# Fused pre-norm layer: second rows' transfers ahead of the block layout, one item per join gap, fewer warming products

## The edit

SyncE sends the rows of chunks 0 and 1 before it lays out the blocks of group (0, 1). ScalarE makes the rows (2, 0) before it copies the keys (1, 1). In the joins the weight products, transposes and alpha and beta products move by a gap or so; three alpha and beta products move behind the vnew or state products. The three `spin` calls go from 7, 5 and 14 products to 1, 1 and 5. On VectorE `lengths` comes after the weights' bounds, and step 3 of the layer norm before `gates_in(1)`.

```diff
@@ -369,11 +369,12 @@
                 sp.dma_start(wkt[h][:, :, :], rk_hbm[TILES * h:TILES * h + TILES, n * P - 1:n * P + P - 1, :].rearrange("t p d -> p t d")
                              ).then_inc(att[h]["rows_in"], 16)
 
-            for h in range(H):
-                keep_rows(0, h)
+            for n in range(2):
+                for h in range(H):
+                    keep_rows(n, h)
             lay_out(0, 1)
             sp.wait_ge(xtd_zero, 1)
-            for n in range(1, N):
+            for n in range(2, N):
                 for h in range(H):
                     keep_rows(n, h)
             bring_back(0, 1)
@@ -729,9 +730,9 @@
             for h in range(H):
                 read_keys(1, h)
             keep_rkT(1, 0)
+            read_keys(2, 0)
             keep_rkT(1, 1)
-            for h in range(H):
-                read_keys(2, h)
+            read_keys(2, 1)
             keep_rkT(2, 0)
             att_xt(0, 0, ATT_FIRST[0])
             read_keys(3, 0)
@@ -1261,11 +1262,11 @@
                 if (k, part) == (4, 0):
                     att_intra(0, 1, ATT_FIRST[1])
                 if (k, part) == (4, 1):
+                    weight_bounds()
+                if (k, part) == (5, 0):
+                    weight_tops()
+                if (k, part) == (5, 1):
                     lengths(1)
-                if (k, part) == (5, 0):
-                    weight_bounds()
-                if (k, part) == (5, 1):
-                    weight_tops()
                 if (k, part) == (6, 0):
                     weight_scales()
 
@@ -1300,9 +1301,9 @@
             dve.tensor_tensor(xg(0, 0)[:, 2:4, :], tl(ATT_FIRST[1][1])[:, 2:4, :], xg(0, 0)[:, 2:4, :], ALU.add).then_inc(att[0]["x1"], 1)
             for u in range(3):
                 prep_at(u, 0, 0, range(2, TILES))
+            prep_at(3, 0, 0)
             gates_in(1)
-            for u in range(3, 5):
-                prep_at(u, 0, 0)
+            prep_at(4, 0, 0)
             log_decay_parts(1)
             prep_at(6, 0, 0)
             att_s(0, 0, ATT_FIRST[0][1])
@@ -1626,7 +1627,7 @@
             for h in range(H):
                 pe.wait_ge(att[h]["wkx"], 1)
                 att_gq(0, h, ATT_FIRST[h])
-            spin(7)
+            spin(1)
             pe.wait_ge(consts, 1)
 
             for h in range(H):
@@ -1637,7 +1638,7 @@
             for h in range(H):
                 att_v(0, h, ATT_FIRST[h])
             decay_sums(0)
-            spin(5)
+            spin(1)
 
             def weight_gram(w, lo, hi):
 
@@ -1663,24 +1664,26 @@
 
                 if k == 1:
                     att_keys(0, part)
-                if k in (2, 3, 4):
-                    q = 2 * (k - 2) + part
-                    weight_gram(q // 3, (0, 11, 22)[q % 3], (11, 22, UNITS)[q % 3])
+                if k == 2:
+                    weight_gram(0, part * UNITS // 2, (part + 1) * UNITS // 2)
+                if (k, part) == (3, 0):
+                    weight_gram(1, 0, 11)
+                if (k, part) == (3, 1):
+                    weight_gram(1, 11, 22)
                 if (k, part) == (4, 0):
+                    weight_gram(1, 22, UNITS)
+                if (k, part) == (4, 1):
                     turn_rk(1, 0)
-                if (k, part) == (4, 1):
+                if (k, part) == (5, 0):
                     turn_rk(1, 1)
-                if (k, part) == (5, 0):
+                    weight_tops()
+                if (k, part) == (5, 1):
                     turn_rk(2, 0)
-                if (k, part) == (5, 1):
+                    weight_spread()
+                if (k, part) == (6, 0):
                     alpha_beta(1, 0)
-                    weight_tops()
-                if (k, part) == (6, 0):
-                    alpha_beta(1, 1)
-                    weight_spread()
                 if (k, part) == (6, 1):
                     turn_rk(2, 1)
-                    alpha_beta(2, 0)
 
             for k in range(1, LEVELS):
                 att_t(0, 0, ATT_FIRST[0], k)
@@ -1694,8 +1697,8 @@
                 ins = pe.matmul(tl((0, JOINED)[i // 2])[:, i, :], XT[0][:, i, :], V[0][:, i, :], start=True, stop=True)
                 if i % 2:
                     ins.then_inc(att[0]["VN_ps" if i // 2 else "VN0"], 1)
+            alpha_beta(1, 1)
             turn_rk(3, 0)
-            alpha_beta(2, 1)
             for i in range(TILES):
                 if i % 2 == 0:
                     pe.wait_ge(att[0]["vnew" if i // 2 else "vnew0"], 1)
@@ -1704,10 +1707,12 @@
                 if i % 2:
                     ins.then_inc(att[0]["O_ps" if i // 2 else "O0"], 1)
             att_sn(0, 0, ATT_FIRST[0][1])
+            alpha_beta(2, 0)
+            alpha_beta(2, 1)
             turn_rk(3, 1)
             alpha_beta(3, 0)
             alpha_beta(3, 1)
-            spin(14, 0)
+            spin(5, 0)
             pe.wait_ge(small_scaled, 2)
             prep_at(5, 0, 0)
             decay_sums(1)
```

## What the kernel has to compute

```python
# attention, per sequence; chunks i of C tokens
rk = x / max(norm(x), 1e-12); wk = shift(rk, 1)          # keys are the rows before
v = x @ W_write.T; beta = sigmoid(x @ W_beta.T)
log_decay = -exp(A_log) * softplus(x @ W_alpha.T + dt_bias)
M = tril(-(beta*wk) @ wk.T * L_mask, -1)
A = solve_triangular(eye - M, eye, lower=True, unit_diagonal=True)
intra = tril(rk @ wk.T * L_mask, -1)
def step(S, ...):                                        # scan over the chunks
    v_new = A @ (beta*v) - A @ (beta*wk*decay_exp) @ S
    o = (rk*decay_exp) @ S + intra @ v_new
    S = chunk_end_decay * S + (wk*tail_decay).T @ v_new
x = x + o @ W_read.T                                     # x here: layernorm(x); plus an outer residual
# feed-forward on layernorm(x)
gate = softmax(x @ Wr + br) * (kept by top-p 0.8)
x = x + sum_e gate[e] * (relu(x @ W1[e] + b1[e]) @ W2[e] + b2[e])
```

## Where the time went without the edit

| | |
|---|---|
| median of 3 runs | 522.88 us |
| lowest and highest | 521.13 and 524.23 us |
| profiled execution, own time | 520.65 us |
| profiled execution, span | 518.8 us |
| TensorE granted clock, mean | 0.98 |
| TensorE busy | 492.9 us, 95% |
| VectorE, ScalarE, GpSimd busy | 428.6, 415.6, 211.0 us |
| first product of slot 0 | 74.46 us |

### Profiler output for the unedited kernel

How to read it: one execution, slowest core, us unless ns; L and a number is a source line. 1 busy time by engine, 2 the same in 40 slices (tenths; PEclk the granted TensorE clock), 3 DMA queues, 4 the chain that set the end, 5 groups by cost and what they waited for, 6 DMA issues and landing times.

```text
span 518.8 us, 13634 instructions
## 1 busy us (share of the span) xinstructions
PE 492.9 (95%) x5063; PEld 384.1 (74%) x5063; DVE 428.6 (83%) x1219; ACT 415.6 (80%) x776; POOL 211.0 (41%) x496
## 2 busy tenths in 40 slices
PE   7986998897999999999999999999998999999997
PEld 6886975775777778767877777777876787676775
DVE  5783479888898988888997898898888887888776
ACT  2463579887797888879887889788888988799994
POOL 7003860588038811884078704881188300000000
PEclk9798699999999999999999999999999999999999
DMA  7914110100201001000100020100100000000000
GB/s 196 307 47 120 30 51 5 44 22 1 57 3 42 2 18 42 21 23 12 47 22 21 7 52 1 43 3 16 42 22 1 12 2 21 1 3 2 21 1 22
DMA packets 32734, 18.26 MB, mean 35 GB/s; under 512 B 9884, under 2 KB 30748, under 8 KB 32668
## 3 DMA queue, kind: packets, MB, share of 16 engines
q1 hardware_dynamic: 32224, 17.19, 12.4%
q10 hardware_dynamic: 444, 0.20, 0.1%
HBM read 12.27 MB, written 5.12 MB: 34 GB/s over the span
## 4 chain that ended last, share of the span: by engine, by line
PE 70%; DVE 19%; issue 5%; ACT 3%; DMA 2%; SPq 0%; DVEq 0%; ACTq 0%
PE bank L1581 25%; PE bank L1598 24%; DVE hp L1203 6%; DVE x_all L1180 2%; ACT hp L678 2%; PE bank L1380 2%; PE bank L1350 2%; PE bank L1337 2%; PE bank L1502 2%; DVE rk L1086 2%; PE bank L1482 1%; PE bank L1475 1%; PE bank L1495 1%; PE bank L1488 1%; PE bank L1406 1%
## 5 line engine op out<-in xcount | busy, mean ns | idle before, releaser
L1581 PEld LDWEIGHTS bank<-w2p,hp 128*128 128x128 f16 x3072 | 190.3, 98 | 75.4 <-issue 13.2
L1581 PE MATMUL bank<-w2p,hp 128*128 128x128 f16 x3072 | 212.5, 219 | 10.2 <-DVE x_all L1180 8.0
L1203 DVE TENSOR_TENSOR hp<-w1f,hp 128x512 f16<-128x512 f32 x256 | 178.5, 697 | 44.0 <-ACT hp L678 41.3
L674 ACT ACTIVATE w1f<-bank,b1s 128x512 f32<-128x512 f32 x256 | 176.8, 691 | 46.9 <-PE bank L1598 35.0
L1598 PE MATMUL bank<-xp,w1p 128*128 128x512 f16 x768 | 207.6, 379 | 1.5 <-ACT hp L678 1.3
L678 ACT ACTIVATE hp<-bank,b1s 128x512 f16<-128x512 f32 x256 | 176.0, 688 | 0.0
L503 POOL TENSOR_TENSOR Yb<-Yb,Yt 128x120 f32<-128x120 f32 (+14 forms) x210 | 89.1, 424 | 16.5
L1598 PEld LDWEIGHTS bank<-xp,w1p 128*128 128x128 f16 x768 | 66.6, 98 | 37.9 <-ACT hp L678 3.8
L501 POOL TENSOR_TENSOR Yt<-Zb,Yb 128x120 f32<-128x120 f32 (+14 forms) x210 | 83.6, 398 | 16.4
L1180 DVE SCALAR_TENSOR_TENSOR x_all<-bank,gates,x_all 128x128 f32<-128x128 f32 x256 | 87.2, 343 | 1.4 <-PE bank L1581 0.7
L475 POOL TENSOR_TENSOR x_all<-Qs,x_all 128x512 f32<-128x512 f32 x6 | 8.4, 1399 | 127.0 <-ACT x_all L552 127.0
(11 more groups left out here) (242 smaller groups left out, 566.8 us busy)
## 6 DMA issues: line engine op xcount, KB each, us to landing
Zb<-lt_blocks SPq DMA_DIRECT2D x7, 512.0 KB, 4.5
x_all<-in_L_attn_out_dram SPq DMA_DIRECT2D x4, 512.0 KB, 5.8
w1f<-in_L_ffn_W_dram SPq DMA_DIRECT2D x1, 2048.0 KB, 10.7
w2f<-in_L_ffn_W_dram SPq DMA_DIRECT2D x8, 256.0 KB, 6.9
rk_rows<-rk SPq DMA_DIRECT2D x8, 256.0 KB, 2.4
out_dram<-x_all SPq DMA_DIRECT2D x7, 256.0 KB, 2.3
wkt<-rk_rows SPq DMA_DIRECT2D x6, 256.0 KB, 2.7
lt_blocks<-LT SPq DMA_DIRECT2D x28, 16.0 KB, 1.5
```

The costliest lines, as they stand in the source:

```text
L674: act.activation(hf[u % 2], bank[UP[u % 2]][:, :], ACT.Relu, bias=b1s[:, e, c:c + 1], scale=H_SCALE).then_inc(m["hf"], 1)
L1203: dve.tensor_tensor(hp[e % 2][:, 1, c, :], hf[u % 2], hp[e % 2][:, 0, c, :], ALU.subtract).then_inc(m["hlo"], 1)
L1581: ins = pe.matmul(dn(n, h, e, i), hp[e % 2][:, a, c, i * P:(i + 1) * P], w2p[:, w, e, c, :], start=(c == 0 and j == 0), stop=(c == FB - 1 ...
```

## A guess before measuring

The prediction took the join chain before slot 0 as the path, with TensorE 95% busy behind it. Gains of 4.3 + 3 + 1.5 less 1.3 make 7.5 us, giving 515.4 us, range 512.5 to 519.5.

## Timing with the edit

Run time went down by 1.1%.

| | before | after |
|---|---|---|
| median | 522.87 us | 516.98 us |
| lowest and highest | 521.13 and 524.23 us | 514.91 and 517.52 us |
| profiled execution, own time | 520.65 us | 516.68 us |
| span | 518.8 us | 514.6 us |
| first product of slot 0 | 74.46 us | 62.72 us |

The ratio is 0.9892 (95% interval 0.9845 to 0.994): 5.9 us faster. The profiled execution of before lay 2.2 us under its median, so the spans of the two traces hold 4.2 us of this.

A forecast was written before the change was run, and what follows sets the result against it.

The forecast's parts named there:

- The idle stretch, 4.3 us: Start, fifth join level: TensorE's wait for rows (2, 0) goes once the chunk 1 rows are stored earlier; gains 4.3 us.
- The clock, 3 us: Start, 50 to 55 and 60 to 65 us: most half-clock work after the idle runs at full clock; 3 us counted.
- Fewer warming products, 1.5 us: Start, first spin (2.87 us): cut to one product, with the decay input behind it nearly ready; gains 1.5 us.
- The last of the three calls: Last spin, ahead of slot 0: it hides behind VectorE, so cutting it gives nothing.
- No charge for the alpha and beta products moved back: Ahead of slot 0's second decays: products moved behind the state product cost nothing beyond the smaller clock term.
- Waiting for the keys, 1.3 us: Early slot 0: GpSimd's solve ends no earlier, so a slot beginning about nine us sooner waits; costs 1.3 us.
- All carried to the end, because TensorE is 95% busy: Behind the start: the whole 7.5 us gain reaches the kernel's end, as TensorE is 95% busy there.
- The way to the other side: Joins, 28 to 45 us: fewer spins bring half clock, layout delays slot 0; about 526 us; slower by over 0.5%: 0.04.

## Review

### Why the prediction held, and the terms that were off

The forecast was 515.4 us, 7.5 us less than before, within 512.5 to 519.5; measured were 516.98 us, 5.9 us less. The direction and the break in the start were read rightly. The charge for the keys was mis-sized, the term for the warming products was no gain, and the start's gain was not carried whole to the end; that the errors nearly cancel is luck.

**Main cause.** With the rows of chunk 1 stored ahead of the block layout, the gap in the start closed; the kernel before with this alone took 517.36 us against 522.58 us of before in the same rounds, most of the gain. With all parts the start ahead of slot 0 became 11.7 us shorter by the traces, but slot 0 then ran into GpSimd's solve of the next group, which ended no sooner (72.35 us, 71.33 before): TensorE waited 4.5 us for the keys that GpSimd copies behind it. With the solve cut by 9 of its 31 steps the changed kernel took 511.77 us; with the solve cut and the stores behind the layout again it took 517.76 us. So with the early store it is the solve, not the start, that holds slot 0. With the stores behind the layout, the whole solve and everything else kept, it took 516.83 us, the same within the intervals as the full change, though slot 0 began nine us later.

**The idle stretch, 4.3 us.** Right. The gap at the fifth level fell from 6.03 to 1.68 us, 4.35 us less, and the store order alone gave a ratio of 0.9918. On top of the other parts little of it reached the end, as said above.

**The clock, 3 us.** Not shown as a gain at the end. From the fifth level's second product to the product with V the work took 5.53 us in place of 9.73, 4.2 us less, and the clock from 40 to 55 us was 1.00 in place of 0.81. But two groups of alpha and beta products moved out of this stretch, so the clock's share is not separated. And half clock came back just ahead of slot 0, behind the wait for the keys, and at 120 to 125 us (0.66, where before had 1.00): over the whole profiled execution the mean granted clock was 0.979, and 0.98 before.

**Fewer warming products, 1.5 us.** Wrong as a term of the sum. The decay products did begin 2.1 us sooner, at 20.14 us. But with only the spins cut the kernel took 525.61 us, 0.7% more than before, and with the spins put back in the changed kernel it took 516.01 us, the same as without. An earlier start of a chain that waits further on is no gain, and the longer wait came with more half clock. The last of the three calls was forecast to give nothing; in the changed kernel TensorE waits 1.95 us for VectorE behind it, so that held.

**No charge for the alpha and beta products moved back.** Right for the end, but something was overlooked. From the product with V to slot 0 the time went from 15.22 to 15.43 us, although nine fewer warming products stand there. In the changed kernel the clock fell to half at 56.2 us, just behind the moved products and with TensorE busy. With the store order alone, where these products stand as before, it was 1.00 from 20 to 70 us. With the full change and all warming products put back, which differs from that kernel only in the moved products and the orders on ScalarE and VectorE, it fell at 56.2 us again, and slot 0 began at 65.32 us in place of 64.27. Both kernels then waited for the keys and took 516.01 and 517.36 us, so no cost shows at the end.

**Waiting for the keys, 1.3 us.** This is the term that failed most. Its mechanism was right, that the solve does not end earlier, but its size was not: slot 0 reached its first key products 10.91 us after its start, in place of 5.26, so 5.65 us were lost, 4.5 us of it in the wait itself. Two things were left out. Slot 0 came 11.7 us sooner and not nine, so it had more to wait. And the solve began two us sooner but slowed down, from 24.7 us (46.60 to 71.33) to 27.7 us (44.62 to 72.35), because it now ran beside slot 0's VectorE work. The timeline after, both engines:

```profile
61.74 0.60 DVE L985 SCALAR_TENSOR_TENSOR S<-S,sc_ced,bank 128x128 f32<-128x128 f32 x2
61.75 0.27 POOL L502 TENSOR_TENSOR Yt<-Zb,Yb 128x48 f32<-128x48 f32 x1
62.10 0.29 POOL L504 TENSOR_TENSOR Yb<-Yb,Yt 128x48 f32<-128x48 f32 x1
62.26 0.75 DVE L1001 SCALAR_TENSOR_TENSOR w1p<-w1f,wmax,w1p 128x512 f16<-128x512 f32 x1
62.47 0.66 POOL L502 TENSOR_TENSOR Yt<-Zb,Yb 128x44 f32<-128x44 f32 x1
...
65.67 0.70 DVE L1204 TENSOR_TENSOR hp<-w1f,hp 128x512 f16<-128x512 f32 x1 [2.66 <-ACT hp L679]
65.91 0.57 POOL L504 TENSOR_TENSOR Yb<-Yb,Yt 128x28 f32<-128x28 f32 x1
```

Eight steps of the solve start just behind one of slot 0's 512-wide VectorE instructions with both operands in SBUF. Each ends only when that one has ended (65.91 + 0.57 = 66.48 against 65.67 + 0.70 = 66.37) and takes 0.3 to 0.5 us more than the same step before, 3.0 us together. The state update at 61.74, which takes one operand from PSUM, leaves the steps beside it at 0.27 and 0.29 us. With the late store, where slot 0 begins after the solve, the solve took 24.7 us (45.26 to 69.91). The Trainium skill, page "SBUF — State Buffer", section "Who interferes with whom", says that a VectorE instruction with two inputs in SBUF contends with a GpSimd instruction that reads SBUF, and that the order of issue decides which one is blocked. The rows agree: the eight steps held back are those that came second.

**All carried to the end, because TensorE is 95% busy.** Wrong. Of the 11.7 us by which slot 0 began sooner, 5.65 us went at the keys and 1.79 us more up to the first store, where the clock over 75 to 80 and 120 to 125 us was 0.83 and 0.66 (1.00 before in both); 4.2 us are left at the end of the traces.

**The sum.** The too small charge for the keys was largely made up by a start that gained more than was counted, 11.7 us by the traces in place of 8.8. Two errors of opposite sign are why 7.5 and 5.9 us lie close, and that is luck. The way to the other side that was named, half clock in the joins from 28 to 45 us, did not come: the clock was 1.00 from 20 to 55 us.

**What stays open.** The store order alone (0.9918), all but the store order (0.9916) and both (0.9892) cannot be told apart by their intervals. For the first and the last the key wait shows why. For the second the cause stays open: its median is 5.75 us under before, but the two traces differ by only 2.1 us (518.8 and 516.7 us), as one execution lay 2.2 us under its median and the other 1.9 us over.

### What to carry to other kernels

When a break in a start-up chain is taken out, look for the next thing that the main loop needs and that did not move, and price the wait from the new start, with the loop's own work slowing it down: here 11.7 us of a shorter start became 4.2 us at the end of the traces. Two fixes of one start need not add (0.9918 and 0.9916 alone, 0.9892 together); try each alone before both are kept. Take out warming products only where the chain behind them runs on; ahead of the wait for the rows they cost nothing here, and taking them out of the kernel before cost 0.7%.

### What the runs showed of the hardware

TensorE's granted clock fell to half while the engine was busy by the profile. With the spins put back it was busy without a gap from 54 to 64 us, with alpha and beta products and then with warming products, and yet the clock was 0.56 and then 0.50 from 56 to 62 us; 28 warming instructions took 6.26 us. In the changed kernel the fall came at the same time, ahead of its 1.95 us of idle (56.9 to 58.9 us) and not behind it:

```profile
56.00:56.20 0.20, 0.20 (x4) 0.20 (x4) 0.19 (x1) 0.16 (x1) 0.15 (x1) 1.00 0.00 0
56.20:56.40 0.20, 0.20 (x4) 0.20 (x3) 0.18 (x2) 0.00 (x0) 0.17 (x1) 0.58 0.00 0
```

With the store order alone, where the alpha and beta products had not been moved, the same 28 instructions ran at full clock, and the clock held through the 0.90 us of idle behind them:

```profile
57.72 3.37 PE L1351 MATMUL bank<-ident 128*128 128x120 f32 x28
61.99 0.63 PE L1553 MATMUL bank<-ident,rk 128*128 128x128 f32 x4 [0.90 <-DVE rk L1087]
```

So neither idle time nor the lack of warming products made the clock fall there. It fell within 2 us of the end of the moved products in all five kernels that have them; that the products did it, and not the orders on ScalarE and VectorE that came with them, is not shown. Whether TensorE's clock falls at a given wait also changed from kernel to kernel: a wait of 2.7 us near 125 us left it at 1.00 before, and one of 2.6 us near 119 us was followed by 0.66 after the change.

GpSimd was slowed by VectorE: 0.3 to 0.5 us for each step that came second, 3.0 us over one solve.
